# Moving a low-rank adapter's down matmuls, the sum behind them and its rounding to earlier places in a software-pipelined MLP kernel

### What does this kernel compute?

```python
def lora_add(base, inp, A, B):
    t = einsum('bri,bni->bnr', A[lora_indices], inp)
    return base + einsum('bor,bnr->bno', B[lora_indices], t) * 0.5
gate = lora_add(einsum('bnh,fh->bnf', x, W_gate), x, A_gate, B_gate)
up   = lora_add(einsum('bnh,fh->bnf', x, W_up),   x, A_up,   B_up)
act  = silu(gate) * up                     # F = 1376
x = x + lora_add(einsum('bnf,hf->bnh', act, W_down), act, A_down, B_down)
x = x + einsum('bct,bcd->bdt', x, W_mix[condition])
```

### What was edited?

Three calls move; no operation is added, removed or resized. On TensorE `adapt_down` of tile i - 1 goes ahead of the second (up) dense group of the last slice; on VectorE `h_sum` goes ahead of the low part of the returned first batch; on ScalarE `h_part` goes ahead of the last slice's silu.

```diff
@@ ScalarE, step
                 act_t(i, 0)
+                h_part(i - 1, first=second)
                 silu(i, 2, second=second)
-                h_part(i - 1, first=second)
                 act_t(i, 1)
@@ VectorE, step
                     b_slice(i + 1, 1)
+                h_sum(i - 1)
                 act_t(i, 0)
-                h_sum(i - 1)
                 h_part(i - 1)
                 mul(i, 2)
@@ TensorE, step
                 dense(i, 2, 0, head=head)
-                dense(i, 2, 1, head=head)
                 if prev:
                     adapt_down(i - 1)
+                dense(i, 2, 1, head=head)
                 adapt(i, 2, 0)
                 adapt(i, 2, 1)
                 if head:
                     act_transpose(i, 1)
                 down(i, 0, head=head)
```

### What does the profiler show before the change?

One profiled execution on the slowest core, in us unless ns is written; L12 is line 12 of the kernel. 1 busy time (PEld: TensorE's weight loads), 2 busy tenths in 40 slices (PEclk: granted clock), 3 DMA queues, 4 the chain that ended last, 5 costly groups with the idle time before them and its releaser, 6 DMA issues.

```text
span 958.8 us, 16509 instructions
## 1 busy us (share of the span) xinstructions
PE 936.1 (98%) x5190; PEld 837.1 (87%) x5190; DVE 508.3 (53%) x837; ACT 342.1 (36%) x581; POOL 0.9 (0%) x7
## 2 busy tenths in 40 slices
PE   6889999999999999999999999999999999999998
PEld 5779888988889988889888889998889888889896
DVE  3854655454655454655555654545654545654543
ACT  4742334232334232333232333232433233433321
POOL 0000000000000000000000000000000000000000
PEclk9889999999999999999999999999999999999999
DMA  8866555456545456545556545566545556545522
GB/s 216 252 134 147 129 133 121 113 132 146 131 116 129 115 134 146 128 122 124 117 135 144 128 121 127 117 135 146 127 117 125 122 135 146 127 114 126 115 63 65
DMA packets 125668, 125.24 MB, mean 131 GB/s; under 512 B 51442, under 2 KB 102132, under 8 KB 123604
## 3 DMA queue, kind: packets, MB, share of 16 engines
q1 hardware_dynamic: 125652, 125.04, 54.7%
HBM read 94.50 MB, written 30.47 MB: 130 GB/s over the span
## 4 chain that ended last, share of the span: by engine, by line
PE 94%; DMA 2%; DVE 2%; SPq 1%; issue 1%; ACT 0%; ACTq 0%; DVEq 0%
PE d_banks L908 30%; PE gu_ps L859 17%; PE gu_ps L856 17%; PE gu_ps L857 17%; PE gu_ps L871 4%; PE gu_ps L873 4%; DMA b_raw<-in_b_all 1%; DMA stage<-in_w_down 1%; PE d_banks L927 1%; PE d_banks L929 1%; PE mix_ps L940 1%; PE t_bank L836 1%; PE mix_ps L939 1%; PE mix_ps L941 1%; DVE b_gu L622 1%
## 5 line engine op out<-in xcount | busy, mean ns | idle before, releaser
L856 PE MATMUL gu_ps<-wgu_hi,xt_hi 128*128 128x480 f32 x768 | 292.6, 381 | 3.6 <-DVE wgu_lo L622 1.9
L859 PE MATMUL gu_ps<-wgu_hi,xt_lo 128*128 128x480 f32 x768 | 292.4, 381 | 0.0
L857 PE MATMUL gu_ps<-wgu_lo,xt_hi 128*128 128x480 f32 x768 | 292.2, 380 | 0.0
L856 PEld LDWEIGHTS gu_ps<-wgu_hi,xt_hi 128*128 128x128 f32 x768 | 144.8, 189 | 27.4 <-DVE wgu_lo L622 2.7
L859 PEld LDWEIGHTS gu_ps<-wgu_hi,xt_lo 128*128 128x128 f32 x768 | 144.4, 188 | 23.1
L857 PEld LDWEIGHTS gu_ps<-wgu_lo,xt_hi 128*128 128x128 f32 x768 | 144.4, 188 | 22.9
L908 PE MATMUL d_banks<-wd_hi,at_hi 128*128 128x256 f32 (+2 forms) x704 | 157.7, 305 | 3.2 <-DVE wd_lo L622 0.6
L908 PE MATMUL d_banks<-wd_lo,at_hi 128*128 128x256 f32 (+2 forms) x704 | 152.7, 298 | 0.0
L908 PE MATMUL d_banks<-wd_hi,at_lo 128*128 128x256 f32 (+2 forms) x704 | 152.5, 298 | 0.0
L441 ACT ACTIVATE at_hi<-stage 128x512 fp32r<-128x512 f32 (+1 forms) x92 | 54.8, 596 | 245.5 <-DMA stage<-turned 245.2
L908 PEld LDWEIGHTS d_banks<-wd_hi,at_hi 128*128 128x128 f32 (+1 forms) x704 | 119.6, 190 | 17.4 <-issue 14.2
(11 more groups left out here) (65 smaller groups left out, 626.4 us busy)
## 6 DMA issues: line engine op xcount, KB each, us to landing
b_raw<-in_b_all SPq DMA_DIRECT2D x128, 204.0 KB, 6.0
a_raw<-in_a_all SPq DMA_DIRECT2D x128, 152.0 KB, 2.4
turned<-blocks SPq DMA_DIRECT2D x61, 256.0 KB, 2.4
stage<-turned SPq DMA_DIRECT2D x244, 64.0 KB, 1.9
xt_raw<-in_x_cols SPq DMA_DIRECT2D x32, 256.0 KB, 6.6
xr<-in_x_rows SPq DMA_DIRECT2D x32, 256.0 KB, 3.1
out<-xr SPq DMA_DIRECT2D x32, 256.0 KB, 6.8
turned<-blocks SPq DMA_DIRECT2D x31, 192.0 KB, 2.4
```

The lines of the kernel that those rows point to most:

```text
L856: nc.tensor.matmul(ps, xt_hi[:, p, c, :], w_hi, start=(c == 0), stop=False)
L857: nc.tensor.matmul(ps, xt_hi[:, p, c, :], w_lo, start=False, stop=False)
L859: last = nc.tensor.matmul(ps, xt_lo[:, p, c, :], w_hi, start=False, stop=(j == 0 and c == HC - 1))
```

### What were the times without the change?

| | |
|---|---|
| time, median of 3 runs | 959.56 us (958.76 to 961.01) |
| the profiled execution's own time | 960.65 us |
| its span in the trace | 958.8 us |
| TensorE matmuls busy | 936.1 us (98%) |
| VectorE busy | 508.3 us (53%) |
| ScalarE busy | 342.1 us (36%) |
| mean granted TensorE clock, share of full speed | 0.992 |
| TensorE's share of the chain of waits that ended last | 94% |

### Faster or slower?

The edit saved 0.98% of the run time.

| | before | after |
|---|---|---|
| time, median of 5 runs each | 959.91 us (958.76 to 961.01) | 950.36 us (948.44 to 951.87) |
| ratio, 95% interval | | 0.9902 (0.9886 to 0.9918) |
| span of the profiled execution | 958.8 us | 950.0 us |
| TensorE matmuls busy | 936.1 us (98%) | 930.3 us (98%) |

The change takes about 9.6 us, 1.0%, off the kernel; the ratio's interval puts the gain between 0.8% and 1.1%. The profiled execution of after took 951.87 us, the slowest of the five, and of before 960.65 us, near the top of its range, so the spans differ by 8.8 us, a little less than the medians.

The account below looks back on a forecast made before the run. The prediction took TensorE, 98% busy, to bound the loop; removing 0.31 us in each of 31 tiles takes 9.6 us from the path, giving 950.0 us, range 947.5 to 954.0.

Parts of the forecast that it names:

- What bounds the loop: TensorE, 98% busy, bounds the loop; one recurring gap, at the down projection's first batch, idle 14.2 us over 31 tiles.
- What ends the gap: The first down batch restarts the output banks, so it waits until VectorE's sum with x has read them.
- How much: At the first down batch TensorE loses 0.25 to 0.46 us per tile; taken as 0.31, 31 times, 9.6 us.
- That the other condition stays ahead: The returned first batch's low part ends at 508.01 or a little later, still 1.5 us ahead of the down batch.
- The way to the other side: VectorE about 0.8 us later per tile would stop TensorE at the adapter, 0.4 us 31 times: about 962 us; slower 0.03.
- The other two moves: On VectorE the sum can end near 507.1, before the down batch; ScalarE's rounding falls into idle time ahead of the silu.

### Why was the prediction right?

The main cause: before the change TensorE stopped in each of 31 tiles at the first down batch, which restarts two banks of PSUM, until VectorE's sum with x had read them. Bringing the adapter's four matmuls, which are the last writers of these banks, ahead of twelve others gave the sum time to end before the batch comes. A tile went from 28.82 to 28.50 us, 0.32 us, which over the 31 tiles, three of which had lost less, makes about 9.7 us; the medians differ by 9.6 us (959.91 to 950.36).

- *What bounds the loop.* The forecast said TensorE, with one recurring gap: right. Both kernels have TensorE 98% busy, and still one was 1% longer. The figure hides most of the gap, since a matmul's recorded end is modelled: the matmul ahead of the stop is recorded as 0.37 us long, which leaves 0.10 us idle. Start against start shows the whole: before the change the batch started 0.47 us after its predecessor where 0.22 us is undisturbed, and after it 0.22 us. The Trainium skill, "Perfetto Trace Analysis", says in its opening remark that, for judging how close a kernel is to roofline, matmul busy time is a bad metric because matmuls are pipelined; this case's trace agrees, with 98% on both sides of the 9.6 us. The Trainium skill, "Perfetto Trace Analysis", advises in its section "Optimization Strategy" to find the gaps on the engine that is to be sped up and the semaphore behind them, and to make that dependency start sooner or finish faster; that is what the change does here, with 0.32 us per tile.
- *What ends the gap.* The profile put the weight load's idle time down to "issue"; the forecast took the sum with x for the cause, since the sum ended 0.15 us before the batch's first matmul started. Right, and shown by moving the adapter's matmuls by other distances, nothing else changed: with the adapter's matmuls 0.44 us later than before, a tile took 29.26 us, 0.44 us longer, and the kernel 972.6 us, with the sum named as releaser 31 times; with them 0.65 us ahead instead of 2.6 us, all of the gain was there (949.6 us).
- *How much.* The forecast took 0.31 us per tile between bounds of 0.25 us (the late start) and 0.46 us (the idle weight load). Measured: 0.32 us. The late start is 0.25 us of it; the other 0.07 us is in the first two matmuls of the batch that had waited, which took 0.34 us to the next start where 0.27 us is undisturbed. Their weight load started 0.03 us ahead of its matmul there, undisturbed 0.22 us, which is likely the reason, but no run tests it alone. The forecast gave no reason for 0.31 between its two bounds, so that it came within 0.01 us is partly luck.
- *That the other condition stays ahead.* The batch also waits for its own operand, the low part (the remainder that VectorE computes) of activations that come back from DRAM, the returned or turned batch. It was said to end 1.5 us before the batch's matmuls; it ended 1.56 us before them, and the sum 2.49 us before.
- *The way to the other side.* The forecast's strongest counter-case: a VectorE that is late with the adapter's input would stop TensorE at the adapter instead. It is real, but rare: in the profiled execution of after, a late store held VectorE's turn up by 1.10 us in one tile, and that tile took 29.34 us, 0.84 us more than the others. The 27 other tiles of that stretch show no such stop: from 160 us on the adapter's input was ready 0.42 to 0.75 us before its first matmul, but for the last tile, where TensorE waits for it with or without the change.
- *The other two moves.* The forecast let the sum go ahead of the returned batch's low part on VectorE, and took the rounding's new place as free. The rounding was: after the change ScalarE still sat idle for 1.38 us before the silu in the tile looked at. By themselves they are not what pays: without them, with the adapter's matmuls alone moved, the kernel took 949.7 us, although the last slice's product then started 1.5 us after the batch, later than before the change (1.24 us); with them alone it took 972.8 us, since the sum could not start sooner and the low part stood behind it. With the adapter's matmuls moved, their place makes no difference that the times show; what it should save is a stop where a turned batch comes back late, since a sum behind that batch's low part is late with it: with the adapter alone moved, one tile in 30 took 28.93 us and not 28.50 us for this.

What stays open is small: how often a store or a batch comes late, so that the earlier sum saves a stop or the earlier adapter meets one. The profiled executions of the whole change, of the adapter alone and of the adapter three matmuls ahead show one such tile each (0.84, 0.43 and 0.65 us longer), all in the first 140 us, and the times don't tell the three kernels apart (950.4, 949.7 and 949.6 us).

### What carries over to other kernels?

When an accumulator bank is reused, the wait is set by its last small writer and the reader behind it: put the writer early enough that the reader ends before the restart, by the size of the measured gap. Going further gained nothing here, and each matmul of advance asks for the writer's own input sooner: three matmuls ahead that input was ready 2.39 to 2.62 us before the writer in nearly all tiles, twelve ahead 0.42 and 0.65 us by turns. Look for such gaps start against start in one period of the loop and multiply by the number of periods; a busy share of 98% can hide a percent. When a reader is moved ahead of other work in its engine's queue without its own input coming sooner, all that stands behind it pays.

### What did the runs show of the hardware that was not expected?

With the sum and its rounding moved ahead and the adapter's matmuls left in place (972.8 us), the low part of the returned batch stood behind the sum on VectorE. The two overlap in the records: the low part started 0.60 us after the start of a sum that is recorded as 0.69 us long, 0.09 us before its end. And the batch's first matmul started 0.06 us after the end of the low part that released it, where in the kernel before it had been 0.15 us after the end of the sum; the profile doesn't tell why. So the second instruction made the batch start 0.37 us later, where 0.57 us had been expected from its duration.

A stop of TensorE cost more than its own length. Behind a late start of 0.25 us the first two matmuls took 0.07 us more to the next start, behind one of 0.62 us 0.10 us more (0.37 us where 0.27 us is undisturbed). That is why a tile of the run above took 0.40 us more than before and not 0.37.
